# Keys, queries and results turned by DMA instead of TensorE, and a new order inside the attention slots

## The chip, the cores and the metric

The kernel runs on one core of a Trainium2 chip. The metric is the device time in microseconds. Before the change it is 2024.24 us, the median of three runs (2024.04 to 2025.43).

## The reference

A two-layer model on 4 sequences of 256 tokens, width 256: dense cross attention, a mixture of 32 experts, windowed latent attention, a quantized feed-forward layer. The change touches only the first attention. For each of 4 sequences it takes the 256 tokens and a context of 1601 rows as keys and values, 1857 in all, with 16 query heads over 4 key/value heads of width 128:

```python
q = (draft_hidden @ Wq.T).reshape(bsz, draft_len, H, HD)
q = _rms_norm(q, q_norm_w).transpose(0, 2, 1, 3)
kv_in = jnp.concatenate([context_hidden, draft_hidden], axis=1)
k = (kv_in @ Wk.T).reshape(bsz, total_len, KVH, HD)
v = (kv_in @ Wv.T).reshape(bsz, total_len, KVH, HD).transpose(0, 2, 1, 3)
k = _rms_norm(k, k_norm_w).transpose(0, 2, 1, 3)
...
q = _rope(q, draft_position_ids)
k = _rope(k, full_position_ids)
...
scores = jnp.einsum('bhqd,bhkd->bhqk', q, k) * SCALE
probs = jax.nn.softmax(scores, axis=-1)
attn = jnp.einsum('bhqk,bhkd->bhqd', probs, v)
attn = attn.transpose(0, 2, 1, 3).reshape(bsz, draft_len, H * HD)
return attn @ Wo.T
```

## The kernel before

The function `attend` does this layer in 16 groups, one for each pair of a sequence and a key/value head. A group has 8 slots; a slot is one query tile (128 tokens of one head) against all 1857 keys. Groups 0, 1, 14 and 15 are written out, the 12 between them run as a loop of two groups each. Each engine has an order written by hand, and semaphores tie the orders together.

In a slot, TensorE (PE) forms the scores of tile i in four PSUM banks of 512, 512, 512 and 321 columns (`form_scores`, L595), and for tile i-1 it turns the probabilities in four portions (`turn_probs`, L604) and multiplies them by the values (`apply_values`, L616). Each matrix is held as the sum of two bf16 halves, called hi and lo, so a product is three matmuls. ScalarE (ACT) takes the exponents of the four banks (L760) and the hi half of each turned portion (L754); VectorE (DVE) takes the four row maxima (L844), their maximum (`negmax`, L846), and the lo half of each portion (L857).

Beside that, each group prepares the next group. The table `SLOTS` says which task stands in which slot and at which of three places (ahead, amid, behind). The tasks are:

- `KV n` (n 0 to 7) projects two tiles of keys and values, the last one a single tile; `Q n` (0, 1) four query heads. ACT copies the PSUM bank `aux` to SBUF. In the slot after it (`projected`, `raw_rows`), DVE sums the squares (L828, L837) and takes the lo half of the values (L832). GpSimd (POOL) then applies norm and rotation to the task, one after another in the order `POOL_ORDER` (`rope`, L695 to L719), and writes `kp` or `qp`.
- `KT n` (0 to 3) and `QT n` (0, 1) turn the rotated keys and queries: up to four 128x128 fp32 tiles through PE into `aux` (L567, L571), hi half by ACT (L741), lo half by DVE (L819) into `K` or `Q`.
- `AT n` (0, 1) turns four finished result tiles of the current group in the same way (L575) into `aT`, and `WO n` multiplies them by the output weights (L582); DVE adds them to `x` (L815). A minus sign in the table means the group before.

All tasks share the single bank `aux`: a task on PE waits until the one before it has been copied out (`FREE`). For the turning tasks that means after the lo half on DVE. Before group 0, the list `FIRST_GROUP` prepares the first group with DVE doing the rotation. SP issues the loads of a group (`load_group`): wkv, kvT, wq and tab once the keys of the group two before are rotated, then wo once `WO 1` of the group two before is done.

## Time and profile before

| | |
|---|---|
| median of three runs | 2024.24 us |
| the profiled execution, device time | 2025.18 us |
| its span, first to last instruction | 2022.9 us |
| PE busy | 1745.9 us, 86% |
| DVE busy | 1457.3 us, 72% |
| ACT busy | 1071.7 us, 53% |
| POOL busy | 1079.1 us, 53% |
| attention, first projection to last addition | 136.28 to 1375.85 us |

The profile lists for each engine the instructions with start and length, and what ended the idle time before them. A busy PE is not a PE at its peak: a matmul's length contains its way through the array, so that back-to-back matmuls overlap, and the distance between starts is the better measure.

### The profile page before, as it was taken

The page shows a single profiled execution, that of the slowest core. Times are in us where ns is not written, and L with a number is a line of the kernel's source. Part 1 is how long each engine was busy: PE and PEld are TensorE (multiplying, and loading weights), DVE is VectorE, ACT ScalarE, POOL GpSimd, SP SyncE. Part 2 cuts the span into 40 slices and gives each one's busy share as a digit, 9 for nine tenths or more (in the row PEclk, how much of TensorE's full clock was granted, in tenths as well). Part 3 has the DMA queues.
Part 4 walks back from the last instruction along what each step waited for, and adds up shares of the span by engine and source line. Part 5 has one row for each costly group of instructions (what it writes and reads, how often), then busy time and mean ns, then how long its engine had stood idle before and what let it go on. Part 6 is the DMA issues. An engine that isn't in the chain of part 4 may idle for free. (4 is left out here: it accounts for less than half of the span.)

```text
span 2022.9 us, 44161 instructions
## 1 busy us (share of the span) xinstructions
PE 1745.9 (86%) x14532; PEld 1335.9 (66%) x14663; DVE 1457.3 (72%) x3945; ACT 1071.7 (53%) x2650; POOL 1079.1 (53%) x1636
## 2 busy tenths in 40 slices
PE   3346999999999999999999999994699999179997
PEld 3334787787787787787787788774455555137974
DVE  7736878877877876877877877862956676576646
ACT  3313676666666676666676676661123333064543
POOL 4512956775775775775775776710046665063110
PEclk9666999999999999999999999996899999585998
DMA  6691021121121121121121020144249898420100
GB/s 257 242 358 75 2 86 39 49 86 42 47 86 49 40 86 45 45 86 44 46 86 52 38 86 12 52 137 178 87 123 276 270 270 237 139 59 16 40 13 25
DMA packets 74760, 202.58 MB, mean 100 GB/s; under 512 B 9945, under 2 KB 40770, under 8 KB 71170
## 3 DMA queue, kind: packets, MB, share of 16 engines
q1 hardware_dynamic: 61346, 163.70, 23.9%
q0 software_dynamic: 9984, 30.42, 4.5%
q10 hardware_dynamic: 3168, 5.24, 0.7%
q8 instruction: 131, 2.15, 0.4%
q14 instruction: 131, 1.07, 0.2%
HBM read 161.67 MB, written 37.66 MB: 99 GB/s over the span
## 5 line engine op out<-in xcount | busy, mean ns | idle before, releaser
L857 DVE TENSOR_TENSOR att_pT<-att_pT 128x512 bf16<-128x512 f32 (+1 forms) x512 | 321.9, 651 | 198.5 <-ACT att_pT L754 195.8
L616 PE MATMUL att_out<-att_V,att_pT 128*128 128x128 bf16 x5760 | 385.9, 219 | 10.0 <-DVE att_pT L857 8.3
L754 ACT ACTIVATE att_pT<-att_pT 128x512 bf16<-128x512 f32 (+1 forms) x512 | 278.3, 572 | 201.1 <-PE att_pT L604 201.1
L616 PEld LDWEIGHTS att_out<-att_V,att_pT 128*128 128x128 bf16 x5760 | 350.2, 98 | 36.7 <-DVE att_pT L857 19.7
L760 ACT ACTIVATE att_prob<-att_scores,att_negmax 128x512 f32<-128x512 f32 (+1 forms) x512 | 329.6, 653 | 15.4 <-DVE att_negmax L846 14.2
L595 PE MATMUL att_scores<-att_K,att_Q 128*128 128x512 bf16 (+1 forms) x1408 | 301.5, 363 | 7.7 <-issue 1.3
L844 DVE TENSOR_REDUCE att_mx<-att_scores 128x1 f32<-128x512 f32 (+1 forms) x512 | 292.2, 631 | 3.9 <-PE att_scores L595 3.8
L604 PE MATMUL att_pT<-att_ident,att_prob 128*128 128x128 f32 x1920 | 278.6, 277 | 17.0 <-issue 17.0
L595 PEld LDWEIGHTS att_scores<-att_K,att_Q 128*128 128x128 bf16 x1536 | 152.8, 99 | 148.6 <-issue 10.3
L555 PE MATMUL att_aux<-att_wkv,att_kvT 128*128 128x256 bf16 x1440 | 187.9, 282 | 42.6 <-DMA att_kvT<-kv_s 21.1
L604 PEld LDWEIGHTS att_pT<-att_ident,att_prob 128*128 128x128 f32 x1920 | 211.8, 142 | 18.7 <-issue 17.8
L555 PEld LDWEIGHTS att_aux<-att_wkv,att_kvT 128*128 128x128 bf16 x1440 | 139.4, 101 | 69.9 <-DMA att_kvT<-kv_s 21.3
L695 POOL TENSOR_TENSOR att_scaled<-att_kvraw,att_kw 128x256 f32<-128x256 f32 x120 | 82.9, 691 | 192.1 <-ACT att_kvraw L735 192.1
L697 POOL TENSOR_TENSOR att_cosd<-att_scaled,att_tab 128x256 f32<-128x256 f32 (+2 forms) x150 | 123.4, 823 | 11.8
L1235 POOL DMA_INDIRECT y_s<-moe_ysb,moe_result_row x80 | 79.3, 991 | 77.9 <-ACT moe_ysb L1343 77.9
L709 POOL TENSOR_TENSOR att_rs<-att_rs,att_nhalf 128x2 f32<-128x2 f32 (+2 forms) x150 | 119.6, 797 | 0.0
L735 ACT ACTIVATE att_kvraw<-att_aux 128x512 f32<-128x512 f32 (+1 forms) x128 | 73.1, 571 | 83.9 <-PE att_aux L555 83.2
L1230 POOL DMA_INDIRECT moe_xg<-xrow_s,moe_token_row x80 | 77.5, 969 | 68.7 <-DVE moe_token_row L1400 44.3
L1333 ACT ACTIVATE moe_silu<-moe_up 128x176 f32<-128x176 f32 x96 | 30.4, 317 | 151.3 <-PE moe_up L1291 151.3
L760 ACT ACTIVATION_READ_ACCUMULATOR att_prob<-att_scores,att_negmax 128x1 f32 x512 | 108.8, 213 | 0.0
L1291 PE MATMUL moe_up<-moe_wa,moe_xT 128*128 128x352 f32 x320 | 107.9, 460 | 0.0
L828 DVE SCALAR_TENSOR_TENSOR att_kjunk<-att_kvraw 128x128 bf16<-128x128 f32 x240 | 84.6, 386 | 0.0
(300 smaller groups left out, 3199.4 us busy)
## 6 DMA issues: line engine op xcount, KB each, us to landing
moe_wa<-in_wa_l SPq DMA_DIRECT2D x80, 480.0 KB
att_kvT<-kv_s SPq DMA_DIRECT2D x16, 1920.0 KB
att_tab<-tab_s SPq DMA_DIRECT2D x16, 960.0 KB
att_wq<-wq_s SPq DMA_DIRECT2D x16, 512.0 KB
att_wo<-wo_s SPq DMA_DIRECT2D x16, 512.0 KB, 3.7
kv_s<-prep_kvhl SPq DMA_DIRECT2D x4, 1920.0 KB
prep_kv<-in_ctx_l SPq DMA_DIRECT2D x4, 1664.0 KB, 8.9
moe_y<-y_s SPq DMA_DIRECT2D x8, 768.0 KB, 4.7
```

The lines of the kernel that those rows point to most:

```text
L555: last = nc.tensor.matmul(o, kvT[:, par, a, c, k0:k0 + P], wkv[:, par, w, c, :], start=(c, a, w) == (0, 0, 0), stop=(c, a) == (DC - 1, 1))
L595: last = nc.tensor.matmul(scores[:, lo:lo + n], Q[:, u, a, i, :], K[:, u, w, lo:lo + n], start=(a, w) == (0, 0), stop=a == 1)
L604: last = nc.tensor.transpose(pT_ps[j % 2][:, m, :], prob[:, i % 2, k0:k0 + P], ident[:, :])
L616: last = nc.tensor.matmul(out_ps[:, i % 2, :], pT[:, i % 2, a, k, :], V[:, par, k, w, :], start=(k, a, w) == (0, 0, 0), stop=(k, a) == (KT ...
L697: eng.tensor_tensor(b.rearrange("p m (e f) -> p m e f", e=2), a.rearrange("p m (e f) -> p m e f", e=2), cos.unsqueeze(2).to_broadcast([P, ...
L709: eng.tensor_tensor(scale, scale, nhalf[:, 0:m], ALU.pow).then_inc(linked, 1)
L754: nc.scalar.activation(pT[:, i % 2, 0, 4 * j:4 * j + m, :], pT_ps[j % 2][:, 0:m, :], ACT.Copy).then_inc(s["pt_hi"], 1)
L760: nc.scalar.activation(prob[:, i % 2, lo:lo + n], scores[:, lo:lo + n], ACT.Exp, bias=negmax[:, i % 4:i % 4 + 1], scale=1.0, accum_out=es[ ...
L828: last = nc.vector.scalar_tensor_tensor(kjunk[:, n % 4, q, :], k_rows, 1.0 / HD, k_rows, ALU.mult, ALU.mult, accum_out=kss[:, n % 4, q:q + 1])
L844: nc.vector.reduce_max(mx[:, i % 2, k:k + 1], scores[:, lo:lo + n], AX.X).then_inc(s["bank_max"], 1)
L857: nc.vector.tensor_tensor(pT[:, i % 2, 1, 4 * j:4 * j + m, :], pT_ps[j % 2][:, 0:m, :], pT[:, i % 2, 0, 4 * j:4 * j + m, :], ALU.subtract) ...
L1291: last = nc.tensor.matmul(up_ps[j % 2][:, 0:GU], rows, w[:, c * GU:(c + 1) * GU], start=c == 0, stop=c == DC - 1)
```

## The change

1. The turning tasks `KT`, `QT` and `AT` leave PE and `aux`. ACT and DVE now take the hi and lo halves from SBUF (`kp`, `qp`, `attn`) into new bf16 buffers `khl`, `qhl`, `ahl`, and SP turns each half with a DMA transpose (`dma_start_transpose`) into `K`, `Q` and `aT`. PE waits for the DMAs' semaphores (`kt_in`, `qt_in`, `at_in`) where it waited for DVE's lo half.
2. In a slot, PE forms the scores of banks 0 and 1, then turns portion 2 and applies the values of portion 0, and then forms banks 2 and 3. Before, the four banks stood together. ACT and DVE follow.
3. `SLOTS` has a fourth place (split), which on ACT lies between the last hi half and the first exponent, and the tasks are spread anew. KV 3 comes ahead of Q 0.
4. SP's order is written as one list: loads, then the turns as `TURNS` orders them. `load_group` is cut into `load_keys` and `load_out`. PE waits for the constants before its first task.

```diff
 SLOTS = [
-    ([], [("KV", 0)], [("KV", 1)]),
-    ([("AT-", 1)], [("KV", 2)], [("WO-", 1)]),
-    ([], [("Q", 0)], [("KV", 3)]),
-    ([], [("Q", 1)], [("KV", 4)]),
-    ([("KT", 0)], [("KV", 5)], [("KV", 6)]),
-    ([("AT", 0)], [("KV", 7)], [("QT", 0)]),
-    ([("KT", 1)], [("WO", 0)], [("QT", 1)]),
-    ([("KT", 2)], [("KT", 3)], []),
+    ([], [], [("KV", 0)], [("KV", 1)]),
+    ([], [("AT-", 1)], [("KV", 2)], [("KV", 3)]),
+    ([("WO-", 1)], [("KT", 0)], [("Q", 0)], []),
+    ([], [], [("Q", 1)], [("KV", 4)]),
+    ([], [("QT", 0)], [("KV", 5)], [("KV", 6)]),
+    ([], [("AT", 0), ("KT", 1)], [("KV", 7)], []),
+    ([], [("QT", 1)], [("WO", 0)], [("KT", 2)]),
+    ([], [("KT", 3)], [], []),
 ]
-FIRST_GROUP = [("KV", 0), ("KV", 1), ("KV", 2), ("Q", 0), ("KV", 3), ("Q", 1), ("KV", 4), ("KV", 5), ("KV", 6),
+FIRST_GROUP = [("KV", 0), ("KV", 1), ("KV", 2), ("KV", 3), ("Q", 0), ("Q", 1), ("KV", 4), ("KV", 5), ("KV", 6),
                ("KV", 7), ("QT", 0), ("QT", 1), ("KT", 0), ("KT", 1), ("KT", 2), ("KT", 3)]
 POOL_ORDER = [x for x in FIRST_GROUP if x[0] in ("KV", "Q")]
+TURNS = [("KT", 0), ("QT", 0), ("AT", 0), ("KT", 1), ("QT", 1), ("KT", 2), ("KT", 3)]
 PER_GROUP = {"KV": PAIRS, "Q": 2, "KT": NB, "QT": 2, "AT": 2, "WO": 2}
 ROPE_STEPS = 8
 ROPE_STEPS_FIRST = 6
@@ -462,6 +463,9 @@
         prob = sc.sb("prob", [P, 2, KP])
         pT = sc.sb("pT", [P, 2, 2, KT, P], BF16)
...
+                def turn(dst, src, done, value, turned):
+                    sp.wait_ge(done, value)
+                    sp.sem_inc(s["turning"], 1)
+                    sp.dma_start_transpose(dst, src).then_inc(turned, 16)
+
+                def turn_task(kind, n, g, u):
+                    for a, half in enumerate(("hi", "lo")):
+                        if kind == "KT":
+                            keys = slice(512 * n, 512 * n + P * quad(n))
+                            turn(K[:, 1 - u, a, keys].rearrange("p (j k) -> p j k", k=P), khl[:, a, keys], s["kt_" + half], nth("KT", n, g + 1), kt_in[n])
+                        elif kind == "QT":
+                            turn(Q[:, 1 - u, a, REP * n:REP * n + REP, :], qhl[:, a, :], s["qt_" + half], nth("QT", n, g + 1), qt_in[n])
+                        else:
+                            turn(aT[:, n, a, :, :], ahl[:, a, REP * n:REP * n + REP, :].rearrange("p h d -> p (h d)"), s["at_" + half], nth("AT", n, g), at_in[n])
+
+                def turns(g, u, prep):
+                    for kind, n in TURNS:
+                        if prep or kind == "AT":
+                            turn_task(kind, n, g, u)
+
+                load_keys(0, 0, 0, 0)
+                for dst, src in ((kw, "kw_l"), (qw, "qw_l"), (ident, "ident_l")):
+                    sp.dma_start(dst[:, :], t[src]).then_inc(s["const"], 16)
+                sp.dma_start(segt_i[:, :], t["segt_l"]).then_inc(s["seg_in"], 16)
+                load_out(0, 0, 0)
+                load_keys(1, 1, 0, 1)
+                load_out(1, 1, 1)
+                for kind, n in FIRST_GROUP:
+                    if kind in ("QT", "KT"):
+                        turn_task(kind, n, -1, 1)
+                load_keys(2, 0, 0, 2)
+                turns(0, 0, True)
+                turn_task("AT", 1, 0, 0)
+                load_out(2, 0, 2)
+                load_keys(3, 1, 0, 3)
+                turns(1, 1, True)
+                with sp.Fori(2, groups // 2) as q:
+                    turn_task("AT", 1, 2 * q - 3, 1)
+                    load_out(2 * q - 1, 1, 2 * ((q + 1) % 2) + 1)
+                    load_keys(2 * q, 0, q // 2, 2 * (q % 2))
...
-                def form_scores(g, u, i):
+                def form_scores(g, u, i, banks):
                     tile = TILES * g + i
-                    if i == 0:
-                        pe.wait_ge(s["qt_lo"], nth("QT", 1, g))
-                    for k, (lo, n) in enumerate(BANKS):
+                    if i % REP == 0:
+                        pe.wait_ge(qt_in[i // REP], 32 * (g + 1))
+                    for k in banks:
+                        lo, n = BANKS[k]
                         if i == 0:
-                            pe.wait_ge(s["kt_lo"], nth("KT", k, g))
+                            pe.wait_ge(kt_in[k], 32 * (g + 1))
                         wait(pe, s["exp_done"], NB * (tile - 1) + k + 1)
...
+                        apply_values(tile, oi, 0, og, opar)
+                    if not last:
+                        form_scores(g, u, i, (2, 3))
                     for x_ in ahead:
                         task(*x_, g, u)
                     if old:
-                        apply_values(tile, oi, 0, og, opar)
-                        turn_probs(tile, oi, 2)
+                        turn_probs(tile, oi, 3)
                         apply_values(tile, oi, 1, og, opar)
-                        turn_probs(tile, oi, 3)
                     for x_ in amid:
                         task(*x_, g, u)
                     if old:
@@ -647,7 +690,7 @@
                     if before:
 
                         bk, bn, _ = before.pop()
-                        before.append((bk, bn, g if bk in ("KT", "QT", "KV", "Q") else g - 1))
+                        before.append((bk, bn, g if bk in ("KV", "Q") else g - 1))
...
-                        hi, _ = halves(kind, n, gt, par)
-                        nc.scalar.activation(hi, aux[:, 0:hi.shape[-1]], ACT.Copy).then_inc(s[kind.lower() + "_hi"], 1)
+                        whole, (hi, _) = halves(kind, n)
+                        if kind == "KT":
+                            act.wait_ge(s["kp_done"], nth("KV", min(2 * n + 1, PAIRS - 1), gt))
+                            wait(act, kt_in[n], 32 * gt)
+                        elif kind == "QT":
+                            act.wait_ge(s["qp_done"], nth("Q", n, gt))
+                            wait(act, qt_in[1 - n], 32 * (gt + n))
+                        else:
+                            act.wait_ge(s["o_done"], TILES * gt + REP * n + REP)
+                            wait(act, at_in[n], 32 * gt)
+                        nc.scalar.activation(hi, whole, ACT.Copy).then_inc(s[kind.lower() + "_hi"], 1)
 
...
+                    ahead, split, amid, behind = (tasks_of(place, prep, first, last) for place in SLOTS[i])
                     tile, oi = TILES * g + i, (i - 1) % TILES
                     old = not (first and i == 0) and not (last and i > 0)
                     if old:
                         probs_high(tile - 1, oi, 0)
                         probs_high(tile - 1, oi, 1)
                     if not (first and i < 2) and not (last and i > 1):
-                        output(tile - 2, (i - 2) % TILES)
+                        output(tile - 2, (i - 2) % TILES, g if i >= 2 else g - 1)
                     for kind, n in projected(i, prep):
                         values_high(kind, n, g + 1, 1 - u)
                     for x_ in ahead:
                         task(*x_, g, u)
                     if old:
                         probs_high(tile - 1, oi, 2)
+                        probs_high(tile - 1, oi, 3)
+                    for x_ in split:
+                        task(*x_, g, u)
                     if not last:
                         exponent(tile, i, 0)
-                    if old:
...
                 def slot(i, g, u, first, prep, last):
-                    ahead, amid, behind = (tasks_of(place, prep, first, last) for place in SLOTS[i])
+                    ahead, split, amid, behind = (tasks_of(place, prep, first, last) for place in SLOTS[i])
                     tile, oi = TILES * g + i, (i - 1) % TILES
                     old = not (first and i == 0) and not (last and i > 0)
                     if old:
                         probs_low(tile - 1, oi, 0)
                         probs_low(tile - 1, oi, 1)
                     if not last:
-                        row_max(tile, i)
+                        row_max(tile, i, (0, 1))
+                    if old:
+                        probs_low(tile - 1, oi, 2)
+                    if not last:
+                        row_max(tile, i, (2, 3))
+                        row_top(tile, i)
+                    if old:
+                        probs_low(tile - 1, oi, 3)
+                        row_sum(tile - 1, oi)
                     for x_ in ahead:
                         task(*x_, g, u)
-                    if old:
-                        row_sum(tile - 1, oi)
-                        probs_low(tile - 1, oi, 2)
-                        probs_low(tile - 1, oi, 3)
+                    for x_ in split:
+                        task(*x_, g, u)
                     for kind, n in projected(i, prep):
```

PE, slot 6 of group 1. `att_aux` with `att_kp` or `att_qp` is a turned task, with `att_wo` a product of a result. The kernel before, slot 6:

```order
L595 MATMUL att_scores<-att_K,att_Q 128x512 x9
L595 MATMUL att_scores<-att_K,att_Q 128x321 x3
L567 MATMUL att_aux<-att_ident,att_kp 128x128 x4
L616 MATMUL att_out<-att_V,att_pT 128x128 x12
L604 MATMUL att_pT<-att_ident,att_prob 128x128 x4
L616 MATMUL att_out<-att_V,att_pT 128x128 x12
L604 MATMUL att_pT<-att_ident,att_prob 128x128 x3
L582 MATMUL att_aux<-att_wo,att_aT 128x256 x12
L616 MATMUL att_out<-att_V,att_pT 128x128 x21
L571 MATMUL att_aux<-att_ident,att_qp 128x128 x4
```

The changed kernel, slot 6:

```order
L635 MATMUL att_scores<-att_K,att_Q 128x512 x6
L644 MATMUL att_pT<-att_ident,att_prob 128x128 x4
L656 MATMUL att_out<-att_V,att_pT 128x128 x12
L635 MATMUL att_scores<-att_K,att_Q 128x512 x3
L635 MATMUL att_scores<-att_K,att_Q 128x321 x3
L644 MATMUL att_pT<-att_ident,att_prob 128x128 x3
L656 MATMUL att_out<-att_V,att_pT 128x128 x12
L621 MATMUL att_aux<-att_wo,att_aT 128x256 x12
L656 MATMUL att_out<-att_V,att_pT 128x128 x21
```

The two turned tasks are gone, and the scores stand as a pair, a portion turned, a value product, and the second pair.

DVE, slot 5 of the same group. `att_kjunk` and `att_V` belong to keys and values projected in slot 4. The kernel before:

```order
L819 TENSOR_TENSOR att_aT<-att_aux,att_aT 128x512
L850 TENSOR_REDUCE att_rsum<-att_es 128x1
L852 RECIPROCAL att_rinv<-att_rsum 128x1
L857 TENSOR_TENSOR att_pT<-att_pT 128x512
L857 TENSOR_TENSOR att_pT<-att_pT 128x384
L828 SCALAR_TENSOR_TENSOR att_kjunk,att_kss<-att_kvraw 128x128 x2
L832 TENSOR_TENSOR att_V<-att_kvraw,att_V 128x2x128
L828 SCALAR_TENSOR_TENSOR att_kjunk,att_kss<-att_kvraw 128x128 x2
L832 TENSOR_TENSOR att_V<-att_kvraw,att_V 128x2x128
L819 TENSOR_TENSOR att_Q<-att_aux,att_Q 128x512
```

The changed kernel:

```order
L915 TENSOR_TENSOR att_pT<-att_pT 128x512
L900 TENSOR_REDUCE att_mx<-att_scores 128x1 x2
L904 TENSOR_REDUCE att_negmax<-att_mx 128x1
L915 TENSOR_TENSOR att_pT<-att_pT 128x384
L908 TENSOR_REDUCE att_rsum<-att_es 128x1
L910 RECIPROCAL att_rinv<-att_rsum 128x1
L874 TENSOR_TENSOR att_ahl<-att_attn,att_ahl 128x512
L874 TENSOR_TENSOR att_khl<-att_kp,att_khl 128x512
L883 SCALAR_TENSOR_TENSOR att_kjunk,att_kss<-att_kvraw 128x128 x2
L887 TENSOR_TENSOR att_V<-att_kvraw,att_V 128x2x128
L883 SCALAR_TENSOR_TENSOR att_kjunk,att_kss<-att_kvraw 128x128 x2
```

The third portion's lo half now stands between the pairs of row maxima, ahead of `negmax`; two lo halves (results, keys) read SBUF where two read the bank `aux`.

SP, end of the start-up and group 0. The kernel before has only the loads of group 1 there:

```order
L518 DMA att_wkv<-wkv_s 128x1024
L518 DMA att_kvT<-kv_s 128x7680
L519 DMA att_wq<-wq_s 128x2048
L520 DMA att_tab<-tab_s 128x1920
L527 DMA att_wo<-wo_s 128x2048
```

The changed kernel, from the loads of group 2:

```order
L524 DMA att_wkv<-wkv_s 128x1024
L524 DMA att_kvT<-kv_s 128x7680
L525 DMA att_wq<-wq_s 128x2048
L526 DMA att_tab<-tab_s 128x1920
L536 DMA_TRANSPOSE att_K<-att_khl 128x4x128 x2
L536 DMA_TRANSPOSE att_Q<-att_qhl 128x4x128 x2
L536 DMA_TRANSPOSE att_aT<-att_ahl 128x4x128 x2
L536 DMA_TRANSPOSE att_K<-att_khl 128x4x128 x2
L536 DMA_TRANSPOSE att_Q<-att_qhl 128x4x128 x2
L536 DMA_TRANSPOSE att_K<-att_khl 128x4x128 x2
L536 DMA_TRANSPOSE att_K<-att_khl 128x3x128 x2
L536 DMA_TRANSPOSE att_aT<-att_ahl 128x4x128 x2
```

The seven turning tasks of a group, two DMAs each, stand behind that group's loads in one queue.

## Rows read from the trace of the kernel before

**Rows 1.** busy time of the engines over the whole span, from the page

```profile
PE 1745.9 (86%) x14532; PEld 1335.9 (66%) x14663; DVE 1457.3 (72%) x3945; ACT 1071.7 (53%) x2650; POOL 1079.1 (53%) x1636
```

**Rows 2.** busy time by stretch: a whole group (1159.01 on), a slot without tasks

```profile
core 0: us, PE busy (x) PEld busy (x) DVE busy (x) ACT busy (x) POOL busy (x), PEclk, DMA share, GB/s
1159.01:1231.59 72.58, 71.01 (x726) 58.10 (x734) 58.74 (x152) 50.54 (x131) 51.28 (x90) 1.00 0.16 61
1328.41:1335.77 7.36, 6.82 (x72) 5.26 (x73) 5.08 (x11) 4.80 (x14) 1.54 (x2) 1.00 0.60 197
```

**Rows 3.** timeline of TensorE (start, length in us), slot 1 of that group

```profile
1168.14 2.30 PE L595 MATMUL att_scores<-att_K,att_Q 128*128 128x512 bf16 x11
1170.28 0.60 PE L575 MATMUL att_aux<-att_ident,att_attn 128*128 128x128 f32 x4
1170.71 0.83 PE L616 MATMUL att_out<-att_V,att_pT 128*128 128x128 bf16 x12
1172.87 1.48 PE L555 MATMUL att_aux<-att_wkv,att_kvT 128*128 128x256 bf16 x12
1174.19 1.33 PE L616 MATMUL att_out<-att_V,att_pT 128*128 128x128 bf16 x21
1175.36 1.47 PE L582 MATMUL att_aux<-att_wo,att_aT 128*128 128x256 bf16 x12
1176.67 1.04 PE L604 MATMUL att_pT<-att_ident,att_prob 128*128 128x128 f32 x8
1177.76 0.59 PE L595 MATMUL att_scores<-att_K,att_Q 128*128 128x512 bf16 x2
```

**Rows 4.** timeline of TensorE: slot 5 of that group, and the slot without tasks

```profile
1211.15 0.83 PE L555 MATMUL att_aux<-att_wkv,att_kvT 128*128 128x256 bf16 x6 [0.72 <-DVE att_aT L819]
...
1333.24 1.59 PE L616 MATMUL att_out<-att_V,att_pT 128*128 128x128 bf16 x21 [0.41 <-DVE att_pT L857]
```

**Rows 5.** who waited for L819 in all (us, times)

```profile
  PE att_aux L555: 15.0, 15
```

**Rows 6.** groups of instructions, 527 to 673 us (busy us, mean ns)

```profile
L760 ACT ACTIVATE att_prob<-att_scores,att_negmax 128x512 f32<-128x512 f32 (+1 forms) x60 | 38.6, 653 | 1.5 <-DVE att_negmax L846 1.4
...
L832 DVE TENSOR_TENSOR att_V<-att_kvraw,att_V 128x256 bf16<-128x256 f32 (+1 forms) x16 | 9.5, 595 | 0.0
...
L819 DVE TENSOR_TENSOR att_Q<-att_aux,att_Q 128x512 bf16<-128x512 f32 x4 | 2.8, 692 | 3.3 <-ACT att_Q L741 3.2
```

**Rows 7.** timeline of GpSimd and ScalarE in the group from 1159.01

```profile
1174.76 0.31 POOL L704 TENSOR_TENSOR att_rs<-att_kss,att_eps 128x2 f32<-128x2 f32 x1 [6.83 <-DVE att_kjunk L828]
...
1227.75 0.40 POOL L719 TENSOR_TENSOR att_kp<-att_cosd,att_rs 128x128 f32<-128x128 f32 x1
...
1229.83 0.51 ACT L741 ACTIVATE att_K<-att_aux 128x384 bf16<-128x384 f32 x1
```

**Rows 8.** timeline at the start of attention

```profile
139.12 0.60 ACT L735 ACTIVATE att_kvraw<-att_aux 128x512 f32<-128x512 f32 x1 [23.66 <-PE att_aux L555]
...
142.46 0.17 DVE L883 CAST att_segt<-att_segt_i 128x8 f32<-128x8 int32 x1 [27.70 <-DMA att_segt_i<-in_segt_l]
...
173.12 0.29 DVE L719 TENSOR_TENSOR att_kp<-att_cosd,att_rs_first 128x128 f32<-128x128 f32 x1
...
185.30 1.91 PE L595 MATMUL att_scores<-att_K,att_Q 128*128 128x512 bf16 x4 [0.22 <-issue]
```

**Rows 9.** timeline at the end of attention

```profile
1371.28 0.37 ACT L766 ACTIVATE att_attn<-att_out,att_rinv 128x128 f32<-128x128 f32 x1 [1.36 <-PE att_out L616]
...
1373.92 1.47 PE L582 MATMUL att_aux<-att_wo,att_aT 128*128 128x256 bf16 x12 [1.50 <-DVE att_aT L819]
```

**Rows 10.** DMA queues (packets, MB, share), one issue (KB, us to landing)

```profile
q1 hardware_dynamic: 61346, 163.70, 23.9%
q0 software_dynamic: 9984, 30.42, 4.5%
...
out<-all_x SPq DMA_DIRECT2D x8, 128.0 KB, 1.7
```

93 lines of the change are left out of this document (47 added, 46 removed).

## The prediction

> **What bounds the kernel now.** I read the page first. TensorE (PE) is busy 86% of the span and DVE 72% [rows 1]. Then I cut attention into groups by the first score matmul of slot 0. The group from 1159.01 takes 72.58 us, and PE is busy for 71.01 of them; DVE has 58.74, ACT 50.54 and POOL 51.28 [rows 2]. The clock granted to PE is 1.00 there, its upper level of 2.4 GHz. Groups 1, 9 and 10 agree within 0.3 us, so one group stands for all.
>
> In the timeline of slot 1, PE runs without a gap. The distances between starts give 0.43 us for four turned tiles (1170.28 to 1170.71), 1.32 for a KV task of two tiles (1172.87 to 1174.19) and 1.31 for a WO task (1175.36 to 1176.67) [rows 3]. The slot takes 1177.76 - 1168.14 = 9.62 us, so the rest, scores, turned probabilities and value products, is 9.62 - 0.43 - 1.32 - 1.31 = 6.56 us. With Q at the price of a KV pair, a group is 8 x 6.56 + 15 key tiles x 0.66 + 2 x 1.3 + 2 x 1.31 + 31 turned tiles x 0.11 = 71.0 us. It lasts 72.58, so PE idles for only 1.6. The largest piece has one cause: a KV task waits until DVE has taken the lo half of the results out of the shared bank (0.72 us in slot 5 [rows 4]; 15.0 us in 15 waits in all [rows 5]).
>
> The slots without tasks, in the last group, are different: 7.36 us [rows 2], with 0.41 of visible idle before the last value products [rows 4]. The difference to 6.56 is 0.8. Where PE has little to do, the way from scores over maxima and exponents back to PE decides.
>
> **The change part by part.** The sum is made against the profiled execution, 2025.18 us (span 2022.9 and 2.3 around it); that is 0.94 above the median of 2024.24.
>
> 1. PE loses 31 turned tiles in a group (15 of keys, 8 of queries, 8 of results): 31 x 0.11 = 3.4 us. The waits behind L819 go with them, 1.0 in a group. PE's work is then 71.0 - 3.4 = 67.6. By the new table, slots 0 to 4 hold 9.2 each (two pair-sized tasks), slot 5 holds 6.56 + 0.66 = 7.2, slot 6 holds 7.9 and slot 7 holds 6.56.
>
> The Trainium skill (TensorE: Matmul & The Clock Gate, Part 4: PE-mode transpose) gives about 275 ns for one turned 128x128 tile in a kernel. The profile's length of one such matmul is of that size too, but the distance of starts is 0.11. By the page's figure the 31 tiles would be worth 8.5 us in a group, and the sum would be some 77 us lower. The distance decides here.
>
> 2. DVE keeps its eight lo halves but reads fp32 from SBUF instead of PSUM. With PSUM as source such an operation took 692 ns, and was not stretched. The nearest with SBUF sources, L832, has half the columns and a mean of 595 [rows 6]; by columns alone it would be near 420. The stretch is when POOL works. So 0.69 to 1.0 us each, and I take 0.9: DVE work rises by 8 x 0.2 = 1.6 in a group, to 60.3. DVE's own part of a slot is 5.08 [rows 2]; the remaining 58.74 - 8 x 5.08 = 18.1 us are tasks. After the eight lo halves (5.5) and two additions (0.8), 11.8 are left for 15 key tiles and 8 query heads, 0.51 each. In slot 5, DVE then has 5.1 + 2 x 0.9 + 4 x 0.51 = 8.9 us against 7.2 on PE. DVE may be late by a few tenths before PE feels it; slot 4 (5.1 + 0.9 + 6 x 0.51 = 9.1) has nothing to spare. I charge 1.6, between 0.5 and 2.5.
>
> 3. The new order in the slot. The values of portion 0 and the third turn come forward, so that PE has work while ACT takes exponents 2 and 3. But when DVE is late, `negmax` moves behind one more lo half (0.7 us [rows 6]), and on ACT a split task (0.6 us for 512 columns [rows 8]) stands ahead of the first exponent. In slots 0 to 4 and 6, PE has 7.9 us or more, which hides it. In slot 7 the chain is: 3.3 us until the fourth bank's scores are formed (2.14 by the distance in [rows 3], with 0.44 and 0.67 between the pairs); an estimated 1.2 for the last maximum, `negmax` and the hops; 0.5 for the key half [rows 7]; 1.3 for two exponents (653 ns each [rows 6]); and 0.7 for PE's turns up to its next scores. That is 7.0 to 7.3 against 6.56. I charge 0.7 (0 to 1.5). In the slots without tasks, the reordering should return about 0.3 of the 0.8.
>
> 4. KT 3 behind POOL. POOL's chain of rotations runs from 1174.76, 15.75 after the group's start, to 1228.15 [rows 7]: 53.4 us, of which at most 51.3 are work [rows 2]; the rest was waiting, above all for Q 0's squares, and with KV 3 ahead of Q 0 it should go. So the last keys are ready at about 15.75 + 51.2 = 66.9. Slot 7 begins at 5 x 9.2 + 8.8 + 7.9 = 62.7 (slot 5 with its charge), and ACT gets to KT 3 some 4.3 later (behind its two last hi halves), at 67.0. Before, it stood there at 70.8 (1229.83 [rows 7]). The two now meet; the margin is zero, and I add 0.4 for it.
>
> 5. The DMA turns. No row shows one. From below: a plain DMA of the same 128 KB landed in 1.7 us [rows 10]. From above: if each 256-byte row of a tile goes as a packet of its own at the mean of the busiest queue, 23.9% x 16 x 2022.9 / 61346 = 0.126 us, a turn of four tiles takes 512 x 0.126 / 16 = 4.0 us; by the software queue (4.5%, 9984 packets: 0.146) 4.7 [rows 10]. I take 2.5 us, nearer to the plain copy, because size and kind of queue are the same. What it has to meet: the lo half of KT 3 leaves DVE 6.3 us into slot 7, 69.0, and PE wants bank 3 of the next group 3.0 us after its start, at 73.3. That leaves 4.3 us. The other turns have 5 us or more. A group's loads stand ahead of KT 0 in SP's queue (16% of a group [rows 2], 11.6 us), but KT 0 is wanted five slots later.
>
> So a group takes 67.6 + 1.6 + 0.7 + 0.4 = 70.3 us instead of 72.6: 2.3 less, and in 15 groups 34.5. The loop's turn-round on PE, every second group, stays. The last group loses two turned tasks and gains in six slots without tasks: 0.9 + 6 x 0.3 = 2.7.
>
> 6. Start. DVE ends the rotations at 173.4, and the scores start at 185.3 [rows 8], because the turns go through one bank one by one. Now PE starts after the constants, near 142.5 instead of 136.3, and the first keys reach DVE at 142.5 + 2.8 + 0.6 = 145.9, where it was free just after its small instructions at 142.46: some 3 us late. Then three lo halves (2.1) and one DMA (2.5) lead to the first scores near 181: 4 us earlier, minus what the later banks wait. I take 3 gained (-3 to 6).
>
> 7. End. The last results are ready at 1371.65 and WO starts at 1373.92 [rows 9], 2.3 later. Now it is two halves (1.3), their hops, and 2.5 of DMA: 1.7 us lost.
>
> Sum: 34.5 + 2.7 + 3 - 1.7 = 38.5 us; 2025.2 - 38.5 = 1986.7, by the median **1986 us**.
>
> **The rivals.**
>
> *The turning queue becomes the bound.* In a group 62 half tiles pass it, and the loads take 11.6 us of it. At 4.0 us for four tiles that is 62.5 + 11.6 = 74.1, at 4.7 it is 72.8 + 11.6 = 84.4. It decides above (70.3 - 11.6) / 15.5 = 3.8 us for four tiles. Price: 1.5 to 11.8 us more than before in 15 groups, 2047 to 2201, in the middle about 2120. For it: rows of 256 bytes are small, and the trace has no transpose. Against it: the loads carry 61 GB/s x 72.58 us = 4.4 MB in 11.6 us of the same queue [rows 2], and the turns 2.0 MB.
>
> The Trainium skill (VectorE: DVE Perf Modes, The three transpose paths) has 1309 ns for one 128x128 tile by DMA. If that were a rate, a group would need 62 x 1.309 = 81 us, and the time would be near 2150. Another page (DMA: Bandwidth & Descriptors) has 261 GB/s for transposes, 8 us in a group. No run here shows either yet.
>
> *A turn lands late in front of a waiting matmul.* The rate suffices, but hi and lo of KT 3, behind those of KT 2, need 8 us instead of 4.3. PE stands 3.7 us at each group's start, behind it scores, exponents and maxima. 74.0 a group: 2025 + 15 x 1.4 + 3 = 2049. For it: the meeting with POOL's end. It turns slower above 6.6 us (4.3 + 2.3).
>
> *PE is free.* DVE's lateness is absorbed, and POOL ends in time: 67.9 a group, 15 x 4.7 = 70 and 4 beside it, 1951. For it: slot 5 before held 5.1 + 1.4 + 2.0 = 8.5 us for DVE by the same count, and PE idled only 1.6 in the whole group. Against: DVE would be busy for 60 of 68 us.
>
> *Nothing changes in sum.* The later `negmax` and split tasks stop PE in every slot by 0.2 to 0.3 us: 72.4 a group, 2020.
>
> **How the numbers follow.** My forecast with its own range of 1965 to 2008 gets 0.50, free PE 0.13, nothing in sum 0.08, late turns 0.12, the queue as bound 0.17. A difference under 0.2% (4 us) can't be told from none. Half of the third case lies inside it or near, so same 0.05; faster 0.50 + 0.13 + 0.03 = 0.66; slower 0.29. The range 1948 to 2062 leaves out most of the queue's case and little at the low end.
>
> **What would show it.** Right: groups of 69 to 71 us, PE without waits for DMA, slot 5 near 8.8 with PE waiting for DVE's lo halves, DVE at 85% and more, ACT's first exponent in slot 7 behind a key half. Step 5 is wrong if PE waits for `att_K`, `att_Q` or `att_aT` from DMA or the queue's share comes near 1. Step 2 is wrong if the lo halves from SBUF take 0.7 or over 1.0 us. Step 4 is wrong if ACT stands long before `att_khl`. The forecast is wrong in sign if a four-tile turn takes more than 3.8 us of the queue.

## The result: 0.8% slower

| | before | changed |
|---|---|---|
| median, us (range, executions) | 2024.14 (2022.11 to 2025.43, 8) | 2041.87 (2036.86 to 2043.24, 7) |
| ratio, with its 95% interval | | 1.0082 [1.0071, 1.0094] |
| profiled execution, us (span) | 2025.18 (2022.9) | 2041.84 (2039.7) |

The forecast was 1986, and its sign is wrong. The page of the changed kernel comes first: busy time and share of each engine, then the busiest DMA queue (packets, MB, share of 16 engines).

```profile
PE 1705.1 (84%) x14022; PEld 1289.2 (63%) x14167; DVE 1460.1 (72%) x3945; ACT 1073.7 (53%) x2650; POOL 1109.2 (54%) x1636
...
q1 hardware_dynamic: 196514, 196.23, 33.8%
```

Beside [rows 1], PE has 41 us less to do, and the time is longer: the work left, and waits took its place. The queue has three times the packets of [rows 10]. A group from its first score matmul of slot 0, and its slot 7, in the view by stretch (us, busy time of each engine, clock, DMA share):

```profile
core 0: us, PE busy (x) PEld busy (x) DVE busy (x) ACT busy (x) POOL busy (x), PEclk, DMA share, GB/s
1167.10:1240.82 73.72, 68.35 (x694) 54.75 (x703) 59.16 (x152) 50.61 (x131) 53.30 (x90) 1.00 0.34 87
1229.67:1238.77 9.10, 7.81 (x90) 6.19 (x88) 7.14 (x18) 4.88 (x14) 8.10 (x18) 1.00 0.32 60
```

The group of [rows 2] took 72.58 us with 71.01 of PE. Now it takes 73.72 with 68.35: PE's waits rose from 1.6 to 5.4 us. The timeline of PE in it (start, length, the idle time before it and what ended it) names them:

```profile
1168.87 0.63 PE L644 MATMUL att_pT<-att_ident,att_prob 128*128 128x128 f32 x4 [0.53 <-DVE att_pT L915]
1193.42 1.24 PE L613 MATMUL att_aux<-att_wq,att_kvT 128*128 128x512 bf16 x5 [1.48 <-DVE all_x L870]
...
1224.89 0.63 PE L644 MATMUL att_pT<-att_ident,att_prob 128*128 128x128 f32 x4 [0.80 <-DVE att_pT L915]
1233.39 0.63 PE L644 MATMUL att_pT<-att_ident,att_prob 128*128 128x128 f32 x4 [0.48 <-DVE att_pT L915]
1239.44 1.33 PE L644 MATMUL att_pT<-att_ident,att_prob 128*128 128x128 f32 x8 [1.42 <-ACT att_prob L813]
```

There are three kinds. The third turn of the probabilities waits for DVE's lo half (L915, four times, 2.0 us); in two of the four, slots 0 and 6 with 0.53 and 0.80 us, that half started only when ScalarE's hi half (L807) had ended, so that the wait is ScalarE's (e9 shows the lines). Query projection 0 waits until DVE has added the output product that stands in front of it in slot 2 (L870, 1.48). Slot 7's exponents are late (L813, 1.42). No wait is for a DMA. Slot 7's wait goes back to GpSimd. Timeline of POOL and ACT at the end of slot 7:

```profile
1237.76 0.40 POOL L762 TENSOR_TENSOR att_kp<-att_cosd,att_rs 128x128 f32<-128x128 f32 x1
1238.19 0.52 ACT L794 ACTIVATE att_khl<-att_kp 128x384 bf16<-128x384 f32 x1 [1.60 <-POOL att_kp L762]
1238.62 0.67 ACT L813 ACTIVATE att_prob<-att_scores,att_negmax 128x512 f32<-128x512 f32 x1
```

The last keys leave POOL 71.1 us after the group's start; ACT, in order, stands 1.6 us at KT 3's hi half, and the exponents stand behind it. In [rows 7] the same half came at 1229.83, 70.8 into the group, from a bank, with no exponent behind it that PE was about to want.

The loop's turn-round, which stands in slot 7 of every second group, hides a part of this: the five groups that contain it, from slot 1 to slot 1, fell from 77.6-79.1 us to 76.7-78.1, while the others rose by 0.5 to 1.1. From the third to the thirteenth group, attention lost nothing in sum (it gained 2.4 us). So where are the 17 us? At the ends. The first scores start 2.9 us later than in [rows 8], and the first slot takes 15.6 us instead of 9.05:

```profile
169.00:188.16 19.16, 3.88 (x18) 2.26 (x18) 11.67 (x44) 6.18 (x12) 2.88 (x6) 0.50 0.23 46
188.16:203.79 15.63, 11.70 (x43) 6.28 (x43) 2.72 (x5) 4.38 (x11) 2.27 (x4) 0.50 0.72 249
```

The granted clock is 0.50 in both stretches, the lower level of 1.2 GHz. It had been there since 121.8 us, ahead of attention, and in the kernel before since 120.3; but there PE worked on turned tiles up to the first scores and the clock rose in the first slot (at 188.6 us, mean 0.82 in the slot), while here PE stood for 14.6 us and it rose only at the slot's end (203.7). The kernel before, from its first turned tile and in its first slot:

```profile
169.20:185.30 16.10, 6.45 (x23) 4.33 (x25) 7.44 (x23) 3.41 (x7) 1.81 (x4) 0.50 0.60 233
185.30:194.35 9.05, 7.42 (x43) 4.64 (x43) 3.19 (x6) 5.37 (x13) 2.00 (x4) 0.82 0.00 0
```

So of the 6.6 us by which the first slot grew, 4.3 are busy time of PE, 11.70 instead of 7.42. The way there, in the timeline (SPq is the queue of DMA issues):

```profile
180.53 0.63 ACT L794 ACTIVATE att_qhl<-att_qp 128x512 bf16<-128x512 f32 x1 [5.68 <-DMA att_Q<-att_qhl]
...
183.86 10.34 SPq L536 DMA_TRANSPOSE att_K<-att_khl  x8
...
188.16 1.06 PE L635 MATMUL att_scores<-att_K,att_Q 128*128 128x512 bf16 x2 [14.59 <-DMA att_K<-att_khl]
```

The two halves of four query heads have one buffer, so the hi half of QT 1 waited 5.68 us for the turn of QT 0, with all key halves behind it; then eight transposes follow one another. The first projection, too, starts 4.9 us later than before the change (141.17 instead of 136.28), since PE now waits for the constants ahead of it. In the last group's first slot, a turn meets POOL's gathers of the windows (timeline, POOL, SPq and PE):

```profile
1312.05 1.20 POOL L999 DMA_INDIRECT att_windows<-ktab_s,att_first_row  x1 [0.52 <-issue]
...
1312.17 2.48 SPq L536 DMA_TRANSPOSE att_K<-att_khl  x2
...
1320.85 0.99 PE L635 MATMUL att_scores<-att_K,att_Q 128*128 128x321 bf16 x3 [2.95 <-DMA att_K<-att_khl]
```

That slot takes 13.2 us instead of 7.6. And at the end, WO waits 4.99 us and then runs at the low clock, 2.72 us for what takes 1.47 in [rows 9]:

```profile
1391.59 2.72 PE L621 MATMUL att_aux<-att_wo,att_aT 128*128 128x256 bf16 x12 [4.99 <-DMA att_aT<-att_ahl]
```

The balance of attention between the two profiled executions, cut at the starts of slot 1, is 18.9 us: start +9.4; groups 0 and 1 +1.8; groups 2 to 12 -2.4; group 13 +1.1; group 14 with the slot behind it +5.4; last group up to its slot 7 +0.6; what comes after that +3.0 (7.75 us instead of 4.21 behind the last results, with 0.5 gained ahead of them). 2.2 us came back outside attention, where nothing was changed.

### The profile page after: what moved, and what is told of

It is laid out like the page before. It is cut to its first block and busy times, and to the rows that moved or that the text cites. A ratio compares the mean times of both kernels' runs of the same rounds, so it can differ in the third digit from the quotient of the medians.

```text
span 2039.7 us, 43692 instructions
## 1 busy us (share of the span) xinstructions
PE 1705.1 (84%) x14022; PEld 1289.2 (63%) x14167; DVE 1460.1 (72%) x3945; ACT 1073.7 (53%) x2650; POOL 1109.2 (54%) x1636
## 5 line engine op out<-in xcount | busy, mean ns | idle before, releaser
L915 DVE TENSOR_TENSOR att_pT<-att_pT 128x512 bf16<-128x512 f32 (+1 forms) x512 | 322.5, 650 | 219.9 <-ACT att_pT L807 218.9
L807 ACT ACTIVATE att_pT<-att_pT 128x512 bf16<-128x512 f32 (+1 forms) x512 | 279.2, 575 | 305.7 <-PE att_pT L644 305.7
L635 PE MATMUL att_scores<-att_K,att_Q 128*128 128x512 bf16 (+1 forms) x1408 | 322.5, 363 | 28.3 <-DMA att_K<-att_khl 20.8
L644 PE MATMUL att_pT<-att_ident,att_prob 128*128 128x128 f32 x1920 | 287.9, 280 | 66.0 <-ACT att_prob L813 34.6
L813 ACT ACTIVATE att_prob<-att_scores,att_negmax 128x512 f32<-128x512 f32 (+1 forms) x512 | 326.0, 649 | 20.4 <-DVE att_negmax L904 19.8
L900 DVE TENSOR_REDUCE att_mx<-att_scores 128x1 f32<-128x512 f32 (+1 forms) x512 | 302.4, 630 | 15.1 <-PE att_scores L635 15.1
L644 PEld LDWEIGHTS att_pT<-att_ident,att_prob 128*128 128x128 f32 x1920 | 220.3, 143 | 129.8 <-issue 112.8
L635 PEld LDWEIGHTS att_scores<-att_K,att_Q 128*128 128x128 bf16 x1536 | 146.3, 99 | 139.2 <-issue 22.7
L738 POOL TENSOR_TENSOR att_scaled<-att_kvraw,att_kw 128x256 f32<-128x256 f32 x120 | 89.8, 749 | 179.4 <-ACT att_kvraw L779 179.4
L740 POOL TENSOR_TENSOR att_cosd<-att_scaled,att_tab 128x256 f32<-128x256 f32 (+2 forms) x150 | 126.0, 840 | 11.8
L813 ACT ACTIVATION_READ_ACCUMULATOR att_prob<-att_scores,att_negmax 128x1 f32 x512 | 107.1, 209 | 0.0
L747 POOL TENSOR_TENSOR att_rs<-att_kss,att_eps 128x2 f32<-128x2 f32 x120 | 40.2, 335 | 116.4 <-DVE att_kjunk L883 116.4
```

The costliest lines, as they stand in the source:

```text
L635: last = nc.tensor.matmul(scores[:, lo:lo + n], Q[:, u, a, i, :], K[:, u, w, lo:lo + n], start=(a, w) == (0, 0), stop=a == 1)
L644: last = nc.tensor.transpose(pT_ps[j % 2][:, m, :], prob[:, i % 2, k0:k0 + P], ident[:, :])
L738: eng.tensor_tensor(a, raw[:, 0:m, :], weight[:, :].unsqueeze(1).to_broadcast([P, m, HD]), ALU.mult).then_inc(linked, 1)
L740: eng.tensor_tensor(b.rearrange("p m (e f) -> p m e f", e=2), a.rearrange("p m (e f) -> p m e f", e=2), cos.unsqueeze(2).to_broadcast([P, ...
L807: nc.scalar.activation(pT[:, i % 2, 0, 4 * j:4 * j + m, :], pT_ps[j % 2][:, 0:m, :], ACT.Copy).then_inc(s["pt_hi"], 1)
L813: nc.scalar.activation(prob[:, i % 2, lo:lo + n], scores[:, lo:lo + n], ACT.Exp, bias=negmax[:, i % 4:i % 4 + 1], scale=1.0, accum_out=es[ ...
```

## The experiments

Each kernel is an edit of the changed one (e5 and e11: of the kernel before), and has a median of its own. Ratios are to the kernel before as measured beside it: 2023.64, 2023.42, 2023.68 and 2022.32 us beside e1 to e4, e5 to e8, e9 to e11 and e12. "A group" is the usual distance from slot 1 to slot 1 in the even groups, which have no turn-round of the loop in them; by this measure the kernel before has 73.1 us and the changed one 73.6.

### e1: the turns leave no transfer

```diff
-                    sp.dma_start_transpose(dst, src).then_inc(turned, 16)
+                    sp.sem_inc(turned, 16)
```

`K`, `Q` and `aT` are filled with 0.01 once before it.

> The changed kernel with every DMA turn left out: SP waits as before and then only raises the semaphore, so keys, queries and results are never turned and the output is not the reference's. All orders and waits stay. Theory A (the steady group of 73.7 us is long because of waits between PE, DVE, ACT and POOL, and DMA costs only at the start, in front of the last group and at the end): groups 2 to 13 stay at 73.2 to 73.7 us, the start gets 12 to 15 us shorter, slot 0 of the last group loses its 3 us wait and the slow clock behind it (4 to 5 us), the end 2.5: about 2021 us. Theory B (the transfers slow the steady state, by their place in the queue or by contention in SBUF): groups fall to 70 to 71 us and the time to 1975 to 1985.

Measured: 2015.22 us, ratio 0.9958 [0.9944, 0.9972]. A group stays at 73.6. The first slot 1 starts 14.6 us earlier, the slot behind group 14 takes 7.45 us. PE's waits from 190 to 1300 us, first this kernel:

```profile
PE att_pT L644 <- ACT att_prob L814: 31.6, 15, 3.5
PE att_pT L644 <- DVE att_pT L916: 26.7, 49, 0.8
PE att_aux L613 <- DVE all_x L871: 17.6, 14, 1.3
```

and the changed kernel:

```profile
PE att_pT L644 <- ACT att_prob L813: 33.2, 14, 4.1
PE att_pT L644 <- DVE att_pT L915: 25.6, 47, 0.8
PE att_aux L613 <- DVE all_x L870: 20.7, 14, 1.5
```

They are the same waits, so neither the queue nor a late turn is what keeps a group at 73.6. The transfers' 27 us (24.8 between the profiled executions) lie elsewhere: 14.6 at the start, 5.7 in the last group's first slot, 1.7 at the end, and 5.7 between the first slot 1 and the last group, where the groups with the turn-round are the shorter ones; behind attention 3.1 us go the other way. What the transfers cost at a turn-round was not followed up.

### e2: output product 1 behind the slot

```diff
-    ([("WO-", 1)], [("KT", 0)], [("Q", 0)], []),
+    ([], [("KT", 0)], [("Q", 0)], [("WO-", 1)]),
```

> The changed kernel with WO of the group before moved in slot 2 from the first place (ahead of the third turn) to the last, so that Q 0 no longer waits for DVE's addition to x. Theory A: PE's idle of 1.48 us in slot 2 goes, slot 2 falls from 10.35 to 9.2 us, 15 groups, 14 to 17 us in all: about 2026. If DVE or ACT bound that slot anyway (rival), it stays near 10 and the time falls by under 5 us.

Measured: 2033.25 us, ratio 1.0053 [1.0036, 1.007]. A group takes 73.0: slot 2 goes from 10.4 to 9.75, slot 3 from 9.42 to 9.11, slot 5 from 7.65 to 8.04. The wait was real, and 0.4 us of it came back in slot 5. The gain of 8.6 us is less than I expected, and not all of it is the edit's: of 10.1 us between the profiled executions, 5.7 lie between the first slot 1 and the last group, while 2.6 come from the start and 3.3 from the last group's first slot (9.9 us instead of 13.2), which the edit does not touch.

### e3: KT 3 behind the first two exponents

```diff
-    ([], [("KT", 3)], [], []),
+    ([], [], [("KT", 3)], []),
```

> The changed kernel with KT 3 moved in slot 7 from ahead of the exponents to behind the second exponent on ACT. In the trace ACT waits 1.6 us there for POOL's last keys, and PE then idles 1.4 us for the exponents. Theory A (that meeting costs the slot): slot 7 falls from 9.1 to 7.5 us; the last keys land at about the same time as before, 1.5 us closer to their use, so slot 0 may give back 0 to 1 us: 8 to 20 us less in all, 2022 to 2034. Rival (the last keys' way POOL, ACT, DVE, DMA sets the group's length): the whole gain comes back as a wait for the keys in slot 0, and the time stays at 2038 to 2044.

Measured: 2028.55 us, ratio 1.0036 [1.0021, 1.005]. A group takes 72.27; slot 7 goes from 9.1 to 7.32 and the next slot 0 from 9.85 to 10.27. POOL's end was slot 7's price: 1.4 us a group remain after what slot 0 gives back, 13 us in all.

### e4: the old order in a slot, with DMA turns

```diff
                     if not last:
-                        form_scores(g, u, i, (0, 1))
-                    if old:
-                        turn_probs(tile, oi, 2)
-                        apply_values(tile, oi, 0, og, opar)
-                    if not last:
-                        form_scores(g, u, i, (2, 3))
+                        form_scores(g, u, i, (0, 1, 2, 3))
                     for x_ in ahead:
                         task(*x_, g, u)
                     if old:
-                        turn_probs(tile, oi, 3)
+                        apply_values(tile, oi, 0, og, opar)
+                        turn_probs(tile, oi, 2)
                         apply_values(tile, oi, 1, og, opar)
+                        turn_probs(tile, oi, 3)
```

ScalarE's and VectorE's rows go back to the old order in the same way.

> The changed kernel (DMA turns, new table of tasks) with the order inside a slot of the kernel before: the four score banks together, split tasks ahead of the third hi half, four maxima together. It separates the two parts of the change. If the pairs help (PE busy while exponents run), groups are 0.5 to 2 us longer than 73.7 and the time is 2050 to 2070. If the pairs cost (negmax behind one more lo half, split tasks in front of the exponents), groups are 1 to 3 us shorter and the time is 1995 to 2025. I lean to the second with 0.55.

Measured: 2074.89 us, ratio 1.025 [1.0233, 1.0267]; groups of 76.2, slot 4 takes 11.0. The waits of PE in one such group (1132.6 to 1208.8 us), and the way to one of them, in slot 4:

```profile
PE att_out L656 <- DVE att_pT L912: 6.4, 5, 2.4
```

```profile
1165.76 0.63 ACT L791 ACTIVATE att_qhl<-att_qp 128x512 bf16<-128x512 f32 x1 [3.48 <-POOL att_qp L759]
1166.42 1.08 DVE L871 TENSOR_TENSOR att_qhl<-att_qp,att_qhl 128x512 bf16<-128x512 f32 x1 [1.49 <-ACT att_qhl L791]
1167.68 1.13 DVE L912 TENSOR_TENSOR att_pT<-att_pT 128x512 bf16<-128x512 f32 x2
1168.41 1.35 PE L656 MATMUL att_out<-att_V,att_pT 128*128 128x128 bf16 x21 [1.65 <-DVE att_pT L912]
```

All five waits stand in front of the last value products (21 matmuls). They want the lo half of portion 2, and in the old order the hi and lo halves of the split task stand ahead of it on ScalarE and DVE; when these wait for POOL, here and in slot 7 (2.42), PE waits too. So the 33 us are the price of the old order with the split tasks in that place. What the pairs of banks give by themselves was not measured apart. My leaning to the second theory was wrong.

### e5: the new order in a slot, with turns on TensorE

```diff
-                        form_scores(g, u, i)
-                    for x_ in ahead:
-                        task(*x_, g, u)
+                        form_scores(g, u, i, (0, 1))
                     if old:
+                        turn_probs(tile, oi, 2)
                         apply_values(tile, oi, 0, og, opar)
-                        turn_probs(tile, oi, 2)
-                        apply_values(tile, oi, 1, og, opar)
+                    if not last:
+                        form_scores(g, u, i, (2, 3))
+                    if old:
                         turn_probs(tile, oi, 3)
+                    for x_ in ahead:
+                        task(*x_, g, u)
+                    if old:
+                        apply_values(tile, oi, 1, og, opar)
```

ScalarE's and VectorE's rows take the new order in the same way.

> The kernel before with the new order in a slot alone: two score banks, third turn and first value product, two more score banks; turns on TensorE and the old table stay. Theory A (the order in a slot is the part of the change that helps, and its worth does not hang on the new turns: taking it out of the changed kernel cost 33 us): 1990 to 2010 us, groups of 71 to 72 us instead of 72.6. Theory B (it helps only with the new table, whose tasks stand where the pairs leave room; in the old table projections and pT copies now stand later in ScalarE's row): 2018 to 2045 us, groups of 72.5 to 73.5. What I expect: A, 2005.

Measured: 2078.06 us, ratio 1.0276 [1.0255, 1.0296]. Both theories fell: groups take 77.4. The waits of PE in one of them (980.2 to 1057.5 us):

```profile
PE att_aux L555 <- DVE att_aT L822: 2.1, 2, 1.1
PE att_aux L582 <- DVE att_K L822: 1.3, 1, 1.3
PE att_aux L555 <- DVE att_K L822: 1.1, 1, 1.1
PE att_aux L567 <- DVE att_K L822: 1.1, 1, 1.1
```

In the new order, a turned task stands nearer to the next user of the one auxiliary bank, and the five waits of 1.05 to 1.3 us are for the lo half that DVE takes out of it; in [rows 5] the same wait was 15.0 us in 15 waits over the whole kernel. So the order costs 54 us with turns on TensorE and the old table, and gains 33 us with turns by DMA and the new table.

### e6: the order of the first turns

```diff
-               ("KV", 7), ("QT", 0), ("QT", 1), ("KT", 0), ("KT", 1), ("KT", 2), ("KT", 3)]
+               ("KV", 7), ("QT", 0), ("KT", 0), ("KT", 1), ("KT", 2), ("KT", 3), ("QT", 1)]
...
-                pe.wait_ge(s["const"], 48)
                 for kind, n in FIRST_GROUP:
                     task(kind, n, 0, 0, 0)
+                pe.wait_ge(s["const"], 48)
```

> The changed kernel with the first group's turns in the order QT 0, KT 0 to KT 3, QT 1 (queries 4 to 7 are first wanted in slot 4), and TensorE's wait for the constants behind the projections of the first group. Theory A (the later start is the one buffer of query halves, 5.7 us of ScalarE's wait for QT 0's turn, ahead of the key turns, and then eight key turns one behind the other): the first scores form 4 to 7 us earlier (181 to 184 instead of 188.2), the banks still come 2.6 us apart, and the time is 2035 to 2038 us. Theory B (the start is paced by VectorE's rope of the last keys, so that the key turns start no earlier): under 2 us, 2040 to 2042.

Measured: 2029.8 us, ratio 1.0033 [1.0023, 1.0044]. More than expected. PE's timeline at the start:

```profile
179.58 1.06 PE L635 MATMUL att_scores<-att_K,att_Q 128*128 128x512 bf16 x2 [10.96 <-DMA att_K<-att_khl]
181.70 1.46 PE L635 MATMUL att_scores<-att_K,att_Q 128*128 128x512 bf16 x3 [1.06 <-DMA att_K<-att_khl]
184.39 1.44 PE L635 MATMUL att_scores<-att_K,att_Q 128*128 128x512 bf16 x3 [1.23 <-DMA att_K<-att_khl]
...
187.57 2.77 PE L606 MATMUL att_aux<-att_wkv,att_kvT 128*128 128x256 bf16 x12
```

The first scores are 8.6 us earlier, and 5.7 earlier than before the change. Two edits share this. With the constants' wait moved, the first projection starts at 136.22 again and DVE ends the rotations at 173.3 instead of 177.3; that is 4.1 of the 8.6. The other 4.5 are the order of the turns. But the banks still come some 2.6 us apart, the clock is still 0.50 (2.77 us for a KV task), and slot 0 still takes 15.7 us. So of the gain over the kernel before, nothing is left (first slot 1 at 195.27, before 194.35). The slot behind group 14 is shorter as well, 8.7 us instead of 13.2, so that the 12.1 us gained in all are not the start's alone.

### e7: the gathers held back

```diff
                 pool.wait_ge(s["row_ready"], 2 + B)
+                pool.wait_ge(s["qk_done"], NB * TILES * (groups - 1) + NB)
```

> The changed kernel with POOL's gathers and stores of the windows held until the last group's first score banks are formed, about 10 us later. Theory A (the last group's first slot took 13.2 us because turns of its keys waited behind the gathers' transfers, and TensorE's clock fell in that wait): the slot goes to 8.5 to 10 us, the wait of 2.95 us for the keys goes, and the time is 2035 to 2038 us. Theory B (the turn is late since its halves are late, as in every group; the gathers cost nothing): the slot stays above 12 us and the time at 2041 to 2042. The gathers end before the attention's end in both, so that they cost nothing there.

Measured: 2036.1 us, ratio 1.0061 [1.0044, 1.0078]. The slot takes 7.45 us, PE no longer waits for a turn there, and the gain is 5.8 us. Two shifts beside it cancel only about: the first slot 1 started 2.7 us earlier in this execution, and the last group took 1.6 longer. Of these, 0.9 are a longer wait of the output product for its turn (1.71 us instead of 0.84, `att_aT` from DMA), presumably because the gathers now meet that turn; 0.5 are one more wait for a lo half. How much a turn meets depends on when the group comes: e6, without this edit, had 8.7 us in the slot, e2 9.9 and e3 12.1.

### e8: the four edits together

> The changed kernel with four edits together: output product 1 of slot 2 behind the slot, KT 3 behind the first two exponents in slot 7, the order of the first turns, the gathers held. If the four costs are separate, their gains add: 8.6 and 13.3 us as measured each by itself, 4 to 6 for the start, 4 to 6 for the gathers, together 31 from 2041.9: 2011 us (2007 to 2016), below the kernel before. If the first two share one chain (slot 7 ends earlier in both cases and slot 0 then waits for KT 3), they give 14 to 16 together instead of 22, and the time is 2016 to 2022.

Measured: 2007.16 us, ratio 0.9917 [0.99, 0.9934], with a group of 71.67. In a group the first two costs add as separate ones do: 0.6 (e2) and 1.35 (e3) from 73.62. In the whole they do not quite: 8.6 + 13.3 + 12.1 + 5.8 = 39.8 us from single edits, 34.7 together. The slot behind group 14 is counted more than once in the sum, since it had shrunk in e2 (3.3 us), e3 (1.0), e6 (4.5) and e7 (5.7).

### e9: e8 with small low halves

The low halves in `khl`, `qhl` and `ahl` are set to zero once before it.

```diff
-                        nc.vector.tensor_tensor(lo, whole, hi, ALU.subtract)
+                        nc.vector.tensor_tensor(lo[:, 0:8], whole[:, 0:8], hi[:, 0:8], ALU.subtract)
```

> The kernel of e8 (four edits) in which VectorE forms only 8 of the 384 to 512 columns of each low half of the turned keys, queries and results (the rest of the halves stays zero), so that VectorE has some 5 us less work in a group while every wait and every turn stays. Theory A (what is left above the group of 70.3 us that was forecast is VectorE's lateness: TensorE waits 2.6 us in a group for the low halves of the probabilities at the third turn): groups without a loop's turn-round go from 71.67 to 69.5 to 70.3, and the time from 2007 to 1985 to 1995. Theory B (TensorE's row itself is the bound and VectorE's lateness only shows where POOL shares its access to SBUF, which goes on): groups of 71.2 to 71.7, 2003 to 2008.

Measured: 1981.9 us, ratio 0.9794 [0.9778, 0.9811]. The view by stretch, e8 first, then e9:

```profile
781.43:853.10 71.67, 68.22 (x695) 54.78 (x703) 60.18 (x152) 50.74 (x131) 53.77 (x90) 1.00 0.33 90
```

```profile
768.60:838.87 70.27, 68.42 (x704) 54.78 (x702) 55.97 (x152) 50.69 (x132) 51.49 (x91) 1.00 0.34 92
```

4.2 us less on DVE and 2.3 less on POOL, 1.4 less in the group: slot 5 goes from 8.04 to 7.41, slot 2 from 9.72 to 9.25, slot 7 from 7.32 to 7.03. That is the price of nearly all of the eight lo halves; the groups with the loop's turn-round gain more (some 1.9 us).

What is left of PE's waits in this group is two, of 0.80 and 0.94 us, at the third turn of slots 6 and 0. The profile puts them down to DVE, but DVE itself stood there, for ScalarE's hi half. Slot 6:

```profile
813.55 1.11 ACT L807 ACTIVATE att_pT<-att_pT 128x512 bf16<-128x512 f32 x2
814.20 1.29 DVE L915 TENSOR_TENSOR att_pT<-att_pT 128x512 bf16<-128x512 f32 x2 [1.11 <-ACT att_pT L807]
815.04 0.63 PE L644 MATMUL att_pT<-att_ident,att_prob 128*128 128x128 f32 x4 [0.80 <-DVE att_pT L915]
```

ScalarE comes to that hi half without a gap, from the exponents of the slot before and a copy of keys and values between them (in slot 0, the hi half of KT 3 is between them). In these two slots ScalarE's row is the bound, and less work on DVE should not help there; e12 bears that out.

### e10: the very last turn on TensorE

For that one turn PE, ACT and DVE do what they did before the change:

```diff
+                    elif kind == "AT":
+                        pe.wait_ge(s["o_done"], TILES * groups)
+                        for m in range(REP):
+                            last = nc.tensor.transpose(aux[:, m * P:(m + 1) * P], attn[:, 4 * n + m, :], ident[:, :])
...
-                        pe.wait_ge(at_in[n], 32 * (gt + 1))
+                        if at_end:
+                            pe.wait_ge(s["at_lo"], nth("AT", n, gt))
+                        else:
+                            pe.wait_ge(at_in[n], 32 * (gt + 1))
```

> The kernel of e8 with the very last turn of the results (after the last tile, four tiles) done on TensorE again, the halves taken from its bank, as in the kernel before. Theory A (two transfers of 2.5 us, one behind the other, stand in the chain at the end, and TensorE's clock falls in the wait): the end of the attention comes 3 to 4 us earlier, 2003 to 2004.5 us. Theory B (the halves' operations and the clock cost as much on the other way): under 1 us, 2006 to 2007.5.

Measured: 2004.01 us, ratio 0.991 [0.9894, 0.9927]. The end in e8's timeline, then in e10's:

```profile
1350.98 0.37 ACT L821 ACTIVATE att_attn<-att_out,att_rinv 128x128 f32<-128x128 f32 x1 [1.36 <-PE att_out L656]
...
1355.93 2.72 PE L621 MATMUL att_aux<-att_wo,att_aT 128*128 128x256 bf16 x12 [4.99 <-DMA att_aT<-att_ahl]
```

```profile
1349.07 0.37 ACT L831 ACTIVATE att_attn<-att_out,att_rinv 128x128 f32<-128x128 f32 x1 [1.36 <-PE att_out L663]
...
1351.71 1.47 PE L628 MATMUL att_aux<-att_wo,att_aT 128*128 128x256 bf16 x12 [1.50 <-DVE att_aT L886]
```

From the last results to WO's end it is 7.67 us in e8 and 4.11 in e10: 2.31 of the way and 1.25 of the clock.

### e11: the new table and order, turns on TensorE

```diff
-    ([("AT-", 1)], [("KV", 2)], [("WO-", 1)]),
-    ([], [("Q", 0)], [("KV", 3)]),
+    ([("AT-", 1)], [("KV", 2)], [("KV", 3)]),
+    ([("WO-", 1), ("KT", 0)], [("Q", 0)], []),
```

and so on: the changed kernel's table, its split tasks among those ahead, on top of e5.

> The changed kernel's table of slots, its order in a slot and its first group, but all turns of keys, queries and results on TensorE as before: the change without its DMA part. Theory A (the pairs need the DMA turns: with turns on TensorE each turned task holds the one auxiliary bank until VectorE's low half, which now comes late in VectorE's row; e5 showed five such waits of 1.06 us and groups of 77): groups of 76 to 79 us, 2065 to 2110 us, so that the DMA turns are worth over 25 us beside the new order. Theory B (the new table was made for the new order and takes the waits away even with turns on TensorE): groups of 72.5 to 74, 2020 to 2045.

Measured: 2134.14 us, ratio 1.0561 [1.0537, 1.0586]; a group takes 81.8 (80.1 to 81.8 in the even ones). It is slower than either theory said. The largest waits of PE in such a group:

```profile
PE att_aux L567 <- DVE att_aT L822: 1.7, 1, 1.7
PE att_aux L582 <- DVE att_Q L822: 1.2, 1, 1.2
PE att_aux L555 <- DVE att_aT L822: 1.1, 1, 1.1
```

There are seven waits for the auxiliary bank, 7.2 us. Beside this kernel, the DMA turns alone are worth 92 us. The new table with the old order and turns on TensorE was not run, so whether the order gains or loses with that table is open.

### e12: squares of three key pairs on ScalarE

```diff
                         probs_high(tile - 1, oi, 2)
+                    for kind, n in projected(i, prep):
+                        squares(kind, n, g + 1)
+                    if old:
                         probs_high(tile - 1, oi, 3)
...
```

DVE leaves out the same squares, except in the first group.

> The kernel of e10 with the sums of squares of the key pairs 5, 6 and 7 (five tiles in a group) on ScalarE instead of VectorE, between ScalarE's copies of the third and the fourth turn, where it waited 1.46 us for TensorE; every result is still computed. Theory A (VectorE's lateness is the bound in slots 5 to 0 and any work taken off it there counts: e9 took some 5 us off it and gained 1.4 us a group and 25 us in all, with the loops' turn-round): VectorE has 2.3 us less in slots 5 and 6, groups of 70.8 to 71.3 instead of 71.67, and 1993 to 2000 us instead of 2004. Theory B (ScalarE's two operations of some 0.45 us a slot delay the copy of the fourth turn and the exponents as much as VectorE gains): groups of 71.5 to 72.5, 2002 to 2015 us.

Measured: 2001.78 us, ratio 0.9889 [0.9872, 0.9905]. Both theories miss: 71.47 a group, 0.2 gained, all in slot 7 (7.14 instead of 7.32). The 2.2 us beside e10 lie inside the spread of the two. DVE does 1.1 us less in a group, in slots 5 and 6, where 2.3 were expected, and ScalarE does 1.5 more. Slots 5, 6 and 0 keep their length: the waits at the third turn in slots 6 and 0 are 0.80 and 0.95 us, as in e8, and DVE stands 1.1 us for ScalarE's hi half in front of both. Theory A had the wrong engine in these slots. It is the fastest kernel here that computes everything: 1.1% below the kernel before.

## Why the forecast was wrong

The four corners, as medians in us:

| | old order | new order |
|---|---|---|
| turns on TensorE, old table | 2024.1 (before) | 2078.1 (e5) |
| turns on TensorE, new table | | 2134.1 (e11) |
| turns by DMA, new table | 2074.9 (e4) | 2041.9 (changed) |

The steps that failed are these: the floor of 67.6 us (1), which has no term for the waits that go back to ScalarE in slots 6 and 0; the zero for the output product (3); the size of KT 3's meeting with POOL (4); and the start and the last group (6 and 7), where the transfers stand in the open.

1. *PE's work, 67.6 a group.* Too low. PE is busy 68.4 instead of 71.0, 2.7 less where 3.4 were expected (by the Trainium skill's 275 ns a turned tile, TensorE: Matmul & The Clock Gate, Part 4, it would have been 8.5, so the distance of starts was the better price), and even with the lo halves nearly gone (e9) a group takes 70.27. Of the 2.7 us between, 0.8 are PE's busy time (68.4 against 67.6), and 1.7 are the two waits in slots 6 and 0, which go back to ScalarE (slot 6 takes 8.81 against 7.9, slot 0 takes 10.25 against 9.2). Step 3 had said that PE's 7.9 us or more in slots 0 to 4 and 6 hide what comes late from ScalarE. In slots 6 and 0 they don't: there the third turn wants a hi half that stands behind exponents left over from slots 5 and 7, the slots where PE has the least to do. That e9's group equals the forecast of 70.3 is an accident: a floor too low and charges for things that e9 takes away. The groups that were said to agree are also misnumbered: within 0.3 us are groups 1, 13 and 14 (72.50, 72.58, 72.77), while group 9 has the turn-round in it (77.16).
2. *DVE's lo halves, charge 1.6.* The size is near, 1.4 by e9, but in part by luck. The charge was for 1.6 us more work on DVE, and e9 takes off 4.2, whole halves. DVE's work rose by 0.4 (59.16 instead of 58.74), since other operations of it became shorter. The sign that was named, slot 5 near 8.8 us, did not come: it took 7.6 to 7.8, with 0.23 us of PE's wait. The durations (770 ns a key half, 758 results, 1138 queries in a group) lie around the 0.9 taken; the query halves are above the upper bound of 1.0. Slots 5 and 6 together took 16.6 us; 16.7 was forecast.
3. *The new slot order, charge 0.7 in slot 7, and nothing for what the table puts in front of others.* This is a step that failed. Output product 1 ahead of turn 3 in slot 2 was given no price. It costs a wait of 1.48, and 0.6 a group after all (e2). The gain from the order itself was not seen either: e4 shows 33 us with the DMA turns and the new table, and e5 shows a loss of 54 us without both. Which of the two turns the loss into a gain is not shown.
4. *KT 3 behind POOL, charge 0.4 with zero margin.* This failed as a size. POOL started at 16.3 instead of 15.75 and needed 54.7 us instead of 51.2, so the last keys came at 71.1 instead of 66.9, and slot 7 took 9.1 where 7.3 to 7.7 was forecast. e3 gives the net price, 1.4. I had assumed that POOL's waits would go; 1.7 us of waits for DVE's squares stayed, and its operations grew longer (first operation of a pair 787 ns, before 725; busy time in the group 53.30, before 51.28).
5. *The turns, 2.5 us for four tiles.* This was right, with luck in the choice between 1.7 and 4.7: 2.4 to 2.5 in the median and 4.3 at most for the key turns whose landing the profile has, and in a steady group no PE wait behind them. The DMA share went from 0.16 to 0.34, about 13 us in a group. The share and e1 set the first rival aside, whose point was 3.8 us. The Trainium skill's 1309 ns for one 128x128 tile (VectorE: DVE Perf Modes, The three transpose paths) does not hold as a rate here: four tiles land in 2.5 us. The Trainium skill's 261 GB/s (DMA: Bandwidth & Descriptors, Latency and other measured facts) is above the 153 GB/s that 2.0 MB in 13.3 us give.
6. *Start, 3 gained.* This failed, 12.4 us off. I counted one DMA of 2.5 us in front of the first scores. I did not count the single buffer of query halves (5.68), nor the eight transposes in a row, which let the banks come only every 2.6 us, nor the clock, which stays at 0.50 through the first slot (4.3 us more of PE's time). e6 returns 8.5 us of it, 4.1 of them by the constants' wait, which the forecast had counted (141.17 measured, 142.5 forecast).
7. *End, 1.7 lost.* Behind the last results 3.5 us were lost: two transfers in a chain, and WO at the low clock (1.25). The last group, forecast 2.7 better, lost 6.0 together with group 14 and its own first slot. That slot, 13.2 us instead of 7.6, takes 7.45 when the gathers are held back (e7).

So for a group: 67.6 + 2.7 (the floor) + 1.4 (lo halves) + 0.6 (output product) + 1.4 (KT 3) = 73.7, measured 73.6. The kernel before took 72.6 to 73.1. The forecast's 34.5 us in 15 groups became a loss of about 0.5, which is 35 of the 55 us by which the profiled execution missed the sum; 12 come from the start, 9 from the last group, 1 from the end, less the 2 outside attention.

Of the rivals, *late turn in front of a matmul* and *the queue as bound* came out on the right side of the time with a mechanism that did not occur in the groups. A late turn did decide in three places that I gave little weight: the first slot, the last group's first, and the last product. *Nothing in sum* had about the right size for the groups, but PE is stopped in five slots (0, 2, 5, 6, 7), and not by 0.2 to 0.3 us in each.

What stays open: whether the 1.7 us of waits in slots 6 and 0 would go if ScalarE had less to do in the slots before them, which no run tries; what the transfers cost at the loop's turn-round; and what the new order is worth apart from the new table.

## What to carry to other kernels

When a transfer takes work off the bound engine, look for the places where that transfer stands alone in the chain (first item, last item, a phase change): in a steady group it was hidden at no cost, at three ends it cost 22 us here, and reordering, or going back to the engine for that one item, returned most of it. Two edits that change who holds a shared bank and when must be tried together and apart: the order alone (e5) and the turns with the table alone (e4) cost over 50 us each, both together 18, and with four small repairs the pair gained 16. Follow a wait one engine further than the profile names: DVE's late lo halves in slots 6 and 0 were ScalarE's late hi halves, and an edit that relieved DVE there (e12) gained 0.2 us. A margin of zero against an engine that ran with waits (POOL) is a cost, not a tie: its waits do not vanish because the ones you can name are moved.

## What the runs showed of the hardware

- POOL's first operation of a key pair takes 725 ns before, 787 in the changed kernel and 793 with all transfers left out (e1). So the turns do not slow it. What changed beside it is that eight of DVE's operations in a group read fp32 from SBUF; in e9, with these nearly gone, POOL is busy 2.3 us less in a group. That the two engines hinder each other there is my reading, which the next point supports; no run changes only that.
- The lo half of four query heads on DVE, 512 columns each time, took 0.69 us in all 30 cases behind the first group's preparation when it read PSUM (the kernel before), and 0.67 to 1.65 us in the same 30 when it read SBUF (the changed kernel); at the start, where POOL is nearly idle, it took 0.68 and 0.69 from SBUF. In e9, with 8 columns instead of 512, the same operation took 0.15 to 1.16 us. In all 14 cases over 0.9 us it had started while POOL worked on 512 columns (L740), and ended about 0.03 us after that operation did. So most of the length there is not the operation's own work.
- At the end, after a stand of 4.99 us for a transfer, the granted clock went from 1.00 to 0.50 and twelve matmuls of 256 columns took 2.72 us instead of 1.47. In the last group's first slot it fell in the wait of 2.95 us. At the start it was at 0.50 already, and after a stand of 14.6 us it came back 15.5 us behind the first scores; in the kernel before, without that stand, it came back 3.3 us behind them. A wait for a transfer at an end is paid twice.
- The issue of a four-tile turn takes 1.2 us in SP's queue and the next starts 1.3 us after it (eight in 10.34 us), while each lands 2.5 us after its start.
